# A cross-attention and FFN kernel: weight rounding between the fused product and its low half

**Profile.** One profiled execution on the slowest core, in us unless ns is written; L12 is line 12 of the kernel. 1 busy time (PEld: TensorE's weight loads), 2 busy tenths in 40 slices (PEclk: granted clock), 3 DMA queues, 4 the chain that ended last, 5 costly groups with the idle time before them and its releaser, 6 DMA issues.

```text
span 396.6 us, 5108 instructions
## 1 busy us (share of the span) xinstructions
PE 373.5 (94%) x1589; PEld 208.8 (53%) x1589; DVE 216.6 (55%) x319; ACT 174.1 (44%) x274; POOL 89.7 (23%) x69
## 2 busy tenths in 40 slices
PE   7699998998899799969999999999999999999995
PEld 5364553643554354535655555565555575555553
DVE  1668995897896988873532222263222246222235
ACT  2599777667766354441352222245222242222220
POOL 2112264154225335258130000040000004000002
PEclk9999998999999999998999999999999999999998
DMA  6980009003004400000020000011000002000002
GB/s 204 364 281 0 2 0 313 5 29 132 0 7 152 148 13 0 0 1 0 0 107 0 0 0 0 0 54 51 0 0 0 0 0 107 0 0 0 0 0 106
DMA packets 15274, 20.59 MB, mean 52 GB/s; under 512 B 1032, under 2 KB 9504, under 8 KB 15264
## 3 DMA queue, kind: packets, MB, share of 16 engines
q1 hardware_dynamic: 15264, 20.46, 14.9%
HBM read 16.27 MB, written 4.19 MB: 52 GB/s over the span
## 4 chain that ended last, share of the span: by engine, by line
PE 67%; DVE 17%; issue 6%; ACT 5%; SPq 2%; DMA 1%; DVEq 0%; ACTq 0%
PE bank L855 17%; PE bank L856 17%; PE bank L864 10%; PE bank L865 9%; PE bank L788 6%; DVE raw L381 4%; PE bank L753 3%; DVE magic L373 3%; PE bank L759 2%; PE bank L743 2%; SPq L196 2%; DVE fused L502 2%; DVE down_q L384 1%; ACT f_hi L689 1%; DVE x_all L399 1%
## 5 line engine op out<-in xcount | busy, mean ns | idle before, releaser
L502 DVE SCALAR_TENSOR_TENSOR fused<-bank,scales,silu 128x512 f32<-128x512 f32 x48 | 36.0, 750 | 113.2 <-PE bank L856 108.6
L864 PE MATMUL bank<-down_q,f_hi 128*128 (+1 forms) x188 | 82.9, 441 | 7.8 <-DVE f_lo L505 7.8
L865 PE MATMUL bank<-down_q,f_lo 128*128 (+1 forms) x188 | 75.0, 399 | 0.0
L855 PE MATMUL bank<-hT_hi,gate_q 128*128 128x512 f16 x192 | 73.5, 383 | 0.0
L856 PE MATMUL bank<-hT_lo,gate_q 128*128 128x512 f16 x192 | 72.9, 380 | 0.0
L855 PE MATMUL bank<-hT_hi,up_q 128*128 128x512 f16 x192 | 72.8, 379 | 0.0
L856 PE MATMUL bank<-hT_lo,up_q 128*128 128x512 f16 x192 | 72.8, 379 | 0.0
L689 ACT ACTIVATE f_hi<-fused 128x512 fp32r<-128x512 f32 x47 | 29.7, 631 | 89.5 <-DVE fused L502 89.5
L686 ACT ACTIVATE silu<-bank,scales 128x512 f32<-128x512 f32 x48 | 32.8, 683 | 72.9 <-PE bank L856 72.6
L289 POOL TENSOR_TENSOR y<-y,raw 128x1024 f32<-128x1024 f32 x18 | 47.8, 2658 | 59.2 <-ACT raw L575 57.3
L788 PE MATMUL bank<-attnT,xT 128*128 128x512 f32 x128 | 57.4, 598 | 0.0
(11 more groups left out here) (72 smaller groups left out, 362.8 us busy)
## 6 DMA issues: line engine op xcount, KB each, us to landing
x_all<-in_x SPq DMA_DIRECT2D x4, 1024.0 KB, 9.2
out_x<-y SPq DMA_DIRECT2D x16, 256.0 KB, 2.0
raw<-in_gate_w SPq DMA_DIRECT2D x6, 512.0 KB, 3.6
raw<-in_up_w SPq DMA_DIRECT2D x6, 512.0 KB, 4.7
raw<-in_down_w SPq DMA_DIRECT2D x6, 512.0 KB, 6.5
ctx_in<-in_ctx_tokens SPq DMA_DIRECT2D x4, 512.0 KB, 5.6
down_s<-in_down_scale SPq DMA_DIRECT2D x1, 256.0 KB, 8.4
attn<-in_wq SPq DMA_DIRECT2D x1, 128.0 KB, 2.1
```

The lines of the kernel that those rows point to most:

```text
L502: nc.vector.scalar_tensor_tensor(fused[:, q, :], gu_bank[q][1][:], col(scales, j * 2 + (IT + q)), silu[:, q, :], ALU.mult, ALU.mult).then_ ...
L855: mm(dst[:], lhsT, hT_hi[:, k, :], start=(k == 0), stop=False)
L864: mm(acc_bank[l][:], hi[:, l * P:(l + 1) * P], rhs, start=start, stop=False)
L865: t = mm(acc_bank[l][:], lo[:, l * P:(l + 1) * P], rhs, start=False, stop=stop)
```

**Starting point.**

- time, median of 3 runs: 400.1 us (400.08 to 400.38)
- span of the profiled execution: 396.6 us
- PE (TensorE) busy: 373.5 us (94%)
- DVE (VectorE) busy: 216.6 us (55%)
- ACT (ScalarE) busy: 174.1 us (44%)
- POOL (GpSimd) busy: 89.7 us (23%)
- PE idle before line 864 (down, high half), ended by DVE's low half: 7.8 us, four waits

**Task.**

```python
def _quantized_matmul(x, w, scale):
    wq = w.astype(jnp.float8_e4m3fn).astype(x.dtype)
    y = jnp.einsum('bsi,io->bso', x, wq)
    return y * scale
...
gate = jax.nn.silu(_quantized_matmul(x, gate_w, gate_scale))   # gate_w [512, 1536]
up = _quantized_matmul(x, up_w, up_scale)                      # up_w   [512, 1536]
fuse = gate * up
return _quantized_matmul(fuse, down_w, down_scale)             # down_w [1536, 512]
...
x = x + _L0_xattn_ref(_layernorm(x, axis=-1), ctx_1024, ...)
x = x + _L0_ffn_ref(_layernorm(x, axis=-1), ...)
```

**Change tried.** In the first eight steps of the first FFN batch, VectorE does the group of weight rounding that it did behind the low half of a step between the fused product and the low half of that step. No other engine's program changes.

```diff
-            def fuse(b, j, q, hi=None, lo=None):
+            def fuse_up(b, j, q):
                 n = b * IT + j * 2 + q
                 dve.wait_ge(silu_done, n + 1)
                 dve.wait_ge(up_filled, n + 1)
                 nc.vector.scalar_tensor_tensor(fused[:, q, :], gu_bank[q][1][:], col(scales, j * 2 + (IT + q)),
                                                silu[:, q, :], ALU.mult, ALU.mult).then_inc(fused_done, 1)
-                dve.wait_ge(f_hi_done, n + 1)
+
+            def split_fused(b, j, q, hi=None, lo=None):
+                dve.wait_ge(f_hi_done, b * IT + j * 2 + q + 1)
                 nc.vector.tensor_tensor(f_lo[:, q, :] if lo is None else lo[:], fused[:, q, :],
                                         (f_hi[:, q, :] if hi is None else hi[:]).bitcast(F32), ALU.subtract
                                         ).then_inc(f_lo_done, 1)
+
+            def fuse(b, j, q, hi=None, lo=None):
+                fuse_up(b, j, q)
+                split_fused(b, j, q, hi, lo)
...
             for n in range(8):
-                fuse(0, n // 2, n % 2)
+                fuse_up(0, n // 2, n % 2)
                 if n in (0, 4):
                     magic_numbers(NB + n // 4)
                 else:
                     round_weights(NB + n // 4, n % 4 - 1)
+                split_fused(0, n // 2, n % 2)
```

**After the run.** Change in run time: +0.53%.

The changed kernel took 402.6 us (median, 15 runs; 400.5 to 404.58) against 400.61 us (15 runs; 399.24 to 402.28) for the kernel before in the same runs. The ratio of the runs (which is not the quotient of the two medians) is 1.0053, 95% interval 1.0032 to 1.0074: slower by about 2.1 us, 1.3 to 3.0 by the interval.

What follows compares the result with a forecast made beforehand. The prediction took TensorE as the bound, except where it waits for a low half. A second down product 4.3 us late, 5.9 us back and 2.4 us of new waits gave +0.8 us: 400.8 us, range 399.0 to 402.6.

Steps and rivals of the forecast that it cites:

- forecast of no change: Whole kernel: a net of +0.8 us, within the margin of no change, leaning slow; chance 0.4 for within 0.2%.
- TensorE's slow clock: Behind the wait before the first down product: idle time long enough to halve the clock, another 1.7 us lost.
- the new waits in the later steps: Steps with a slow rounding last 6.1 us against 5.25: 0.8 us in each of about three steps, +2.4 us.
- the reason given for the gain: After the second down product TensorE is behind VectorE and hardly waits, so 5.9 us come back.
- the 6.25 us taken: Step 0, between fused product and low half: the time that three magic numbers were to take.
- The second down product: TensorE, first FFN batch: it comes at 140.3 instead of 136.06, 4.3 us late.
- later waits of 4.2 us: TensorE's two later waits for low halves go, with the 1.7 us of slow clock behind them: 5.9 us back.
- The magic group of step 4: Second magic group: may still hide; if it takes 6.25 us beside GpSimd, its low half is 1.5 us later: 402.4 us.
- the slow rounding of 3.29 us: VectorE in about three steps: a rounding of 3.29 us makes the step last 6.1 us against 5.25.

**Why the forecast of no change was wrong.**

The main cause of the slower time is the new order in the first two steps, 0 and 1. There TensorE has done the gate and up products that it may do ahead and waits for a low half, and the new order puts VectorE's rounding in front of it. TensorE's first wait became 6.95 us instead of 0.97, and its clock fell to half within it. From the fused product of step 0 to that of step 3 it took 21.71 us instead of 17.12: 4.6 us lost. From step 3 to step 11 it took 46.89 us instead of 48.52: 1.6 us gained. With the change undone in steps 0 and 1 and kept in the other six the kernel took 397.59 us, faster than before (ratio 0.9940, interval 0.9904 to 0.9976), where the whole change gave 402.6 us (ratio 1.0053).

The forecast was 400.8 us. What failed in it are the sizes of two losses, that of TensorE's slow clock and that of the new waits in the later steps, and the reason given for the gain. Of the 1.8 us between forecast and measurement, 0.5 lies in the kernel before, which took 400.61 us beside the changed one and 400.1 us in the three runs that the forecast starts from.

Point by point:

- The prediction said that the first down product would start about 5.5 us later. Measured from step 0's fused product it came 8.27 us after it (135.00 - 126.73) instead of 2.29 (127.83 - 125.54): 6.0 us later. This step held in size, in part by luck, as two errors partly cancel: the three magic numbers were shorter than the 6.25 us taken (4.71), but the low half behind them stood still for a GpSimd product and took 2.82 us instead of 0.69.
- It said that the idle time would halve the clock and put that at 1.7 us, the loss that it read behind the last wait of the kernel before, 3.09 us. This term was too small. The clock was at 0.50 and 0.64 in the two windows of 3 us behind the longer wait, which is 2.6 us of work; with TensorE kept busy through the wait by thirty extra matmuls, so that the clock stayed at 1.00, steps 0 to 3 took 2.5 us less and the kernel 400.17 us (ratio 1.0010). The second down product, which was to come 4.3 us late, came 5.4 us late (15.90 us after step 0's fused product instead of 10.52).
- It said that later waits of 4.2 us and their 1.7 us of slow clock would go, because TensorE is then behind VectorE, and that new waits of about 2.4 us would come. The old waits and the slow clock went, but for another reason than the delay: with the magic group moved in step 0 alone the same first wait stood there, the last wait was back at 3.07 us, and the kernel took 404.37 us. It is the new order of the later steps that makes VectorE's rounds short enough: with steps 2 to 7 in the new order and no delay in front, steps 3 to 11 took 46.91 us, as with the whole change. The new waits were 0.83 + 1.15 + 0.82 + 0.24 = 3.0 us, not 2.4 (the prediction's own terms, 6.13 - 5.25 us in three steps, give 2.6). The magic group of step 4, which was to hide or, if slow, to decide for a slower kernel, took 5.58 us beside GpSimd, and the wait behind it was 1.15 us of the 3.0.
- It took the slow rounding of 3.29 us as the price of a later step. The rounding fell to 1.23 us and the low half behind it took 2.84 us: nearly the same sum (4.07 us for 3.29 + 0.69 = 3.98), with the stall on another instruction. With GpSimd's products of the last two groups cut to one column the low halves took 0.68 us, TensorE had no wait left after the first, and the kernel took 397.82 us.
- The sum was 4.3 - 5.9 + 2.4 = +0.8 us, and the result +2.1 us (1.3 to 3.0 by the interval). With the measured sizes it is 5.4 - 5.9 + 3.0 = +2.5 us; in the trace the stretch from step 0 to step 11 grew by 3.0 us, and the remaining 0.5 us is not traced to a term. "No change, leaning slow" had the right sign of the sum with its largest costs too small; the time is at the upper end of the range given.

**What to carry to other kernels.**

Before work is put into a wait of one engine, ask whether another engine is waiting for what stands behind that wait, step by step: here the same edit loses 4.6 us up to step 3, where TensorE is ahead in the first two steps, and gains 1.6 us in the rest, where VectorE's rounds had held TensorE up. When a move lengthens TensorE's idle time, add the slow clock behind it as a term of its own, and read its size from windows, since here it was as large as what is left for the wait itself (2.5 and 2.1 us). A change that acts in several steps is best tested step by step; it can be right in most of them.

**What was not expected of the hardware.**

- Some VectorE instructions did not run slower beside a GpSimd product, but ended only after it: a low half (two operands in SBUF) that started 0.46 us after a GpSimd product took 2.84 us and ended 0.55 us after the product's end, three magic numbers took 5.58 us beside products and 1.89 us with the products cut to one column, while a fused product with one operand in PSUM ran 0.74 us at 154.26 us beside a product that began at 154.04. The Trainium skill, page "SBUF — State Buffer", section "SBUF: two separate sides", describes a shared port pair that is locked for the whole instruction, between GpSimd's instructions and VectorE's in a two-port mode or, where the GpSimd instruction reads SBUF, with two SBUF inputs. By that rule the stalled low halves and the free fused product are what one would see, and this trace agrees, 2.84 against 0.68 us.
- Moving the instruction that meets the GpSimd product does not remove the stall. It followed the order: 3.29 us on the rounding of `down_q` in the old order, 2.84 us on the low half in the new one. The product itself did not move: it waits for ScalarE's square and began 2.58 us after step 3's fused product in the old order (145.24 - 142.66) and 2.60 us after it in the new one (151.04 - 148.44).
- Thirty matmuls of thrown-away work made the changed kernel faster, from 1.0053 to 1.0010 of the kernel before (402.6 and 400.17 us, medians of two sets of runs). In the traces it is the clock: 1.00 instead of 0.50 and 0.64 behind the wait, 2.5 us less from step 0 to step 3, while the first low half came no sooner and the later steps took 46.89 us with and without the matmuls.
